# Row maxima of the queries turned on VectorE in 32x32 blocks instead of on TensorE

### Which function is being tuned?

```python
def layer(x):                       # x: 8 x 512 x 128, one sequence of 512 tokens per core
    x = x + 0.5 * ffn(layernorm(x)) # 8 experts, F = 512, weighted by two softmaxes of the router
    x = x + attn(layernorm(x))
    return x + 0.5 * ffn(layernorm(x))

def attn(x):                        # 16 heads of width 8
    q, k, v = heads(x @ Wqkv + bqkv)
    logits = q @ k.T * 8 ** -0.5
    p1, p2 = heads4(x @ W1p), heads4(x @ W2p)
    lines = normalized(pluecker(p1, p2))             # six numbers per token and head
    logits += (lines @ (lines @ J6.T).T) * plucker_scale[head]
    logits = where(causal, -inf, logits)
    return (softmax(logits) @ v) @ Wout + bout
```

### What does the change do?

VectorE turns the maxima of pairs one to seven in 32x32 blocks (`turn_maxima`). A pair's maxima now take 32 columns of `mx`, which is cleared once at the start, so that a turned block holds 32 queries of the eight rows. Four transfers per pair, one for each block of 32 partitions, write them to the queries' row. The last pair is turned on TensorE as before. Two turns of queries and keys and one product with the values stand behind other fills.

```diff
-        mx = sb("mx", [P, NP, 2 * NT])
-        mt = sb("mt", [2 * NT, 2, P], F32R)
+        mx = sb("mx", [P, NP, QUAD])
+        mx_t = sb("mx_t", [P, 2, QUAD])
+        mt = sb("mt", [2 * NT, P], F32R)
...
-        TURNED_SINGLY = {(2, 2): (0, 6), (2, 4): (1, 6), (3, 2): (0, 7), (3, 4): (1, 7)}
+        TURNED_SINGLY = {(2, 2): (0, 6), (2, 5): (1, 6), (3, 1): (0, 7), (3, 4): (1, 7)}
...
-        VALUES = {(2 * g + 4 + s, i): [(g, jt) for jt in js] for g in range(NG - 2) for s, i, js in ((0, 2, (0,)), (0, 5, (1,)), (1, 2, (3, )), (1,4,(2,)))}
+        VALUES = {(2 * g + 4 + s, i): [(g, jt) for jt in js] for g in range(NG - 2) for s, i, js in ((0, 2, (0,)), (1, 0, (1,)), (1, 2, (3,)), (1, 4, (2,)))}
+
+        def m_rows(p):
+
+            return 64 * (p // 2 + 1) - (32 if p == NP - 1 else 0)
...
-            for a in range(NP):
-
-                sp.wait_ge(m_free, FILLS * (a + 1) + (3 if a < NP - 1 else 1))
-                for hh in range(2):
-                    row = qt[HP * hh + K - 1:HP * hh + K, a, :].bitcast(F32)
-                    sp.dma_start(row.rearrange("a (t c) -> a t c", c=P),
-                                 mt[NT * hh:NT * (hh + 1), a % 2, :].bitcast(F32)).then_inc(m_row[a % 2], 16)
+
+            for a in range(NP - 1):
+                sp.wait_ge(m_turned, a + 1)
+                for b in range(P // QUAD):
+                    rows = qt[K - 1:K + HP:HP, a, :].bitcast(F32).rearrange("h (t c) -> h t c", c=P)
+                    sp.dma_start(rows[:, :, QUAD * b:QUAD * (b + 1)],
+                                 mx_t[QUAD * b:QUAD * b + 2 * NT, a % 2, :]).then_inc(m_row[a % 2], 16)
+
+            sp.wait_ge(m_free, FILLS * NP + 1)
+            for hh in range(2):
+                row = qt[HP * hh + K - 1:HP * hh + K, NP - 1, :].bitcast(F32)
+                sp.dma_start(row.rearrange("a (t c) -> a t c", c=P),
+                             mt[NT * hh:NT * (hh + 1), :].bitcast(F32)).then_inc(m_row[(NP - 1) % 2], 16)
...
+            link(nc.vector.memset(mx[:], 0.0))
...
-            def maxima_out(a, m):
-
+            def turn_maxima(a):
+
+                dve.wait_ge(m_free, FILLS * (a + 1))
                 if a >= 2:
-                    dve.wait_ge(m_row[a % 2], 32 * (a // 2))
-                return nc.vector.tensor_copy(mt[:, a % 2, :], m[0:2 * NT, 3 * P:])
+                    dve.wait_ge(m_row[a % 2], m_rows(a - 2))
+                nc.vector.transpose(mx_t[:, a % 2, :], mx[:, a, :]).then_inc(m_turned, 1)
 
             def row_maxima(a):
                 for part, ts in enumerate(((0, 1), (2,), (3,))):
...
                         m = filled()
                         for t in ts:
                             last = row_max(a, hh, t, m, junk[(fills - 1) % 3])
-                        if part == 1 and hh == 0 and a:
-                            last = maxima_out(a - 1, m)
                         last.then_inc(m_free, 1)
+                if a < NP - 1:
+                    turn_maxima(a)
...
-            maxima_out(NP - 1, filled()).then_inc(m_free, 1)
+            nc.vector.tensor_copy(mt[:], filled()[0:2 * NT, 3 * P:]).then_inc(m_free, 1)
...
-                return nc.tensor.transpose(m[0:2 * NT, 3 * P:], mx[:, a, :], ident[:])
+                return nc.tensor.transpose(m[0:2 * NT, 3 * P:], mx[:, a, 0:2 * NT], ident[:])
...
-                if part == 1 and hh == 0 and a:
-                    last = maxima(a - 1, m)
                 last.then_inc(m_full, 1)
...
                 if g == 0:
-                    pe.wait_ge(m_row[p % 2], 32 * (p // 2 + 1))
+                    pe.wait_ge(m_row[p % 2], m_rows(p))
```

More of the change, by code:

```diff
@@ L48, in macaron_block @@
     PROBS = 5 * BANK
+    QUAD = 32
     QSCALE = float(DH) ** -0.5
@@ L227, in macaron_block @@
         m_free = sem("m_free")
+        m_turned = sem("m_turned")
         s_full = sem("s_full")
@@ L447, in _ @@
             for i in range(2):
-                sp.wait_ge(m_row[i], 32 * NP // 2)
+                sp.wait_ge(m_row[i], m_rows(NP - 2 + i))
         CONST_IDENT, CONSTS = 3, 5 + 3 * NT + 7
```

### What did one profiled run look like?

The page is one execution under the profiler, slowest core; times in us unless marked ns, Lnnn a source line. Parts: engine busy times, 40 slices in busy tenths (PEclk is TensorE's granted clock), DMA queues, the critical chain, the costliest instruction groups (busy, mean ns, idle before and its releaser), DMA issues.

```text
span 214.7 us, 3422 instructions; the slowest of 8 cores (211.0 to 214.7 us)
## 1 busy us (share of the span) xinstructions
PE 206.9 (96%) x1115; PEld 151.9 (71%) x1115; DVE 151.1 (70%) x408; ACT 142.5 (66%) x271; POOL 99.6 (46%) x130
## 2 busy tenths in 40 slices
PE   5999997999999999999999999999999999999994
PEld 1577885888888888467655545677788888888884
DVE  2778538676676897998999943649568676767681
ACT  2498674767776664599977685357767776766651
POOL 5107566975754934261234352200437755764420
PEclk9999999999999999999999999999999999999999
DMA  3994059928500000000000000530037800000001
GB/s 70 294 269 150 6 130 293 308 54 264 159 23 0 0 0 3 2 2 4 1 1 1 4 3 3 170 123 3 3 75 298 297 20 0 0 0 0 0 3 49
DMA packets 16497, 16.55 MB, mean 77 GB/s; under 512 B 2016, under 2 KB 10848, under 8 KB 16480
## 3 DMA queue, kind: packets, MB, share of 16 engines
q1 hardware_dynamic: 16192, 16.33, 25.5%
q10 hardware_dynamic: 288, 0.01, 0.1%
HBM read 16.01 MB, written 0.29 MB: 76 GB/s over the span
## 4 chain that ended last, share of the span: by engine, by line
PE 78%; DVE 9%; DMA 6%; ACT 3%; issue 1%; POOL 1%; SPq 0%; ACTq 0%
PE psum L1147 19%; PE psum L1148 18%; PE psum L1149 18%; PE psum L1364 5%; PE psum L1405 4%; PE psum L1334 3%; DMA shared<-cw_dram 3%; PE psum L1387 3%; DMA x_sb<-in_L_attn_x 2%; DMA cw_dram<-cw_rows 2%; PE psum L1285 2%; PE psum L1437 1%; DVE qt L879 1%; DVE junk L1074 1%; PE psum L1417 1%
## 5 line engine op out<-in xcount | busy, mean ns | idle before, releaser
L875 DVE TENSOR_TENSOR psum<-psum,shared 128x512 f32<-128x512 f32 x62 | 43.1, 698 | 32.3 <-ACT shared L629 32.2
L629 ACT ACTIVATE shared<-psum 128x512 f32<-128x512 f32 x62 | 37.0, 600 | 35.5 <-PE psum L1149 35.5
L1147 PE MATMUL psum<-xt_hi,w_hi 128*128 128x512 f32 x126 | 50.0, 397 | 0.0
L1148 PE MATMUL psum<-xt_lo,w_hi 128*128 128x512 f32 x126 | 49.7, 395 | 0.0
L1149 PE MATMUL psum<-xt_hi,w_lo 128*128 128x512 f32 x126 | 49.7, 394 | 0.0
L879 DVE TENSOR_TENSOR qt<-psum,qt 128x512 fp32r<-128x512 f32 x62 | 42.2, 681 | 0.2 <-ACT qt L636 0.2
L485 POOL TENSOR_TENSOR w_lo<-w_raw,w_hi 128x512 fp32r<-128x512 f32 x21 | 27.1, 1294 | 30.9 <-ACT w_hi L672 30.6
L636 ACT CAST qt<-psum 128x512 fp32r<-128x512 f32 x62 | 36.1, 582 | 2.3 <-DVE psum L875 2.2
L491 POOL TENSOR_TENSOR shared<-shared 128x512 f32<-128x512 f32 x14 | 18.1, 1292 | 25.6 <-DVE shared L915 25.5
L1147 PE MATMUL psum<-qt,w_hi 128*128 128x512 f32 (+1 forms) x72 | 27.5, 382 | 1.4 <-DVE qt L879 1.4
L1147 PEld LDWEIGHTS psum<-xt_hi,w_hi 128*128 128x128 f32 x126 | 23.8, 189 | 6.3 <-issue 0.4
(11 more groups left out here) (178 smaller groups left out, 293.6 us busy)
## 6 DMA issues: line engine op xcount, KB each, us to landing
shared<-cw_dram SPq DMA_DIRECT2D x16, 256.0 KB, 7.3
w_raw<-in_L_ffn_w_gate SPq DMA_DIRECT2D x8, 256.0 KB, 5.6
w_raw<-in_L_ffn_w_up SPq DMA_DIRECT2D x8, 256.0 KB, 5.5
w_raw<-in_L_ffn_w_down SPq DMA_DIRECT2D x8, 256.0 KB, 7.1
kcat<-in_L_ffn_w_gate SPq DMA_DIRECT2D x6, 256.0 KB, 5.9
kcat<-in_L_ffn_w_up SPq DMA_DIRECT2D x6, 256.0 KB, 6.0
kcat<-in_L_ffn_w_down SPq DMA_DIRECT2D x6, 256.0 KB, 7.8
x_sb<-in_L_attn_x SPq DMA_DIRECT2D x2, 128.0 KB, 3.3
```

Of the source, the lines that this page charges most:

```text
L629: nc.scalar.activation(s_buf[:, f % 2, :], gate(n, f), ACT.Silu).then_inc(silu_done, 1)
L875: nc.vector.tensor_tensor(up(n, f), up(n, f), s_buf[:, f % 2, :], ALU.mult).then_inc(h_done, 1)
L1147: nc.tensor.matmul(o, a_hi, b_hi, start=start, stop=False)
L1148: nc.tensor.matmul(o, a_hi, b_lo, start=False, stop=False)
```

### What were the times without the change?

| | |
|---|---|
| time, median of 3 runs | 216.12 us (215.89 to 216.41) |
| the profiled execution | 216.78 us, span 214.7 us on its slowest core (others 211.0 to 214.3) |
| busy in the span | PE 206.9 us (96%), DVE 151.1 us (70%), ACT 142.5 us (66%), POOL 99.6 us (46%) |
| granted clock of TensorE | 1.000 on seven cores, 0.999 on one |
| chain that ended last | PE 78%, DVE 9%, DMA 6%, ACT 3% |

### What happened to the run time?

The kernel now needs 0.6% less time.

The changed kernel took 214.66 us (214.49 to 214.79) against 216.19 us before in the same comparison: a ratio of 0.994, with a 95% interval of 0.9923 to 0.9958. A second comparison of the same two kernels gave 214.95 against 216.36 us, a ratio of 0.9945 (0.9915 to 0.9975).

What follows compares the result with a forecast made beforehand. The prediction took TensorE as the bound, with VectorE close behind. Of at most 1.2 us given back by TensorE, half was estimated to survive, 0.5 to 0.6 us, giving 215.6 us, range 214.8 to 216.5.

Steps and rivals of the forecast that it cites:

- The price of a turn on TensorE: Row-maxima stretch: each small turn of maxima removed from TensorE takes 0.20 us of the chain; six give at most 1.2 us.
- VectorE eats half of the gain: Row-maxima stretch: VectorE has 0.25 to 0.5 us spare per 5 us, so 0.5 to 0.6 us of TensorE's gain survives.
- The price of VectorE's turn: Row-maxima stretch: a 128x32 block turn costs VectorE 0.25 to 0.3 us with its wait, against about 0.2 us removed.
- The other side: Row maxima: VectorE becomes the bound, seven turns add 0.2 us each, 216.9 us, less some TensorE gain 216.6; slower 0.20.
- The moved places: Moved turns of pairs six and seven and moved product with the values: only shift work within TensorE, no gain counted.
- the clearing: Start of VectorE's program: the cleared half of the maxima is set while VectorE waits for the tokens, so costs nothing.
- The transfers: Four per pair start half a pair earlier than the two did, are read over a pair later, and cost nothing.

### Why the prediction had the limiting engine right and several terms wrong

The forecast was a gain of 0.5 us, to 215.6 us, out of 1.2 us given back by TensorE. The direction was right. Measured were 214.66 us in one comparison and 214.95 us in another, gains of 1.5 and 1.4 us, almost three times the forecast. Of the two times one lies 0.14 us under the low end of the range, 214.8 us, and the other 0.15 us above it. That a time so near the edge can still fall in the range is in part luck, as errors of both signs stand in the sum: TensorE's turns were worth 0.9 us and not 1.2, the loss on VectorE did not happen, and the places and the part outside the span were put at nothing.

**The main cause.** This is the largest part of the gain, 0.8 us. TensorE no longer turns the maxima of seven pairs. The attention, from the first turn of queries to the first turn of the joined outputs, went from 43.5 to 42.7 us on every core, and TensorE's busy time in it from 43.10 to 42.30 us. With those seven turns put back on TensorE, unread and beside VectorE's, the attention took 43.6 to 43.7 us and the kernel 215.81 us. So TensorE's work on the turns is most of what the stretch got shorter by, and TensorE bounds it, as the prediction said. The steps add up: with the moved places alone the attention took 0.4 to 0.5 us more than before, with VectorE's copies out of the bank replaced by its own turns and their transfers 0.3 us less than that, and with TensorE's seven turns gone another 0.9 us less, 0.7 to 0.8 us in all.

**The price of a turn on TensorE.** It was read as 0.20 us of the chain of waits that ended last, and six of them as at most 1.2 us; the seventh turn that goes was left at nothing. Put back, seven cost 0.9 us, 0.13 us each. A piece of the chain is what one operation holds of it; it is not always what the chain shrinks by when the operation goes, since other waits can then come last.

**The step that failed: VectorE eats half of the gain.** The prediction held that VectorE, with 0.25 to 0.5 us to spare in 5, had too little room for its new turns, so that only half of the 1.2 us would come through. The half was an estimate with no sum behind it. The price of VectorE's turn was right: 0.25 to 0.3 us with its wait was forecast, 0.25 to 0.28 us were read. That it reaches the end was wrong. With VectorE's seven turns left out altogether the attention still took 42.7 us. VectorE had 34.4 us of work in the 43.5 us before, and with its turns left out it waited 1.6 us for TensorE's row logits, against 0.3 us with them. A busy share of 4.7 us in 5 in one window did not make VectorE the next limit. Why 0.8 and not 1.2 to 1.4 us came through is open: it isn't VectorE's turns. The weight loads of the row logits waited 5.8 us for VectorE's maxima to free a bank after the change and 4.0 us before. But they also waited 5.4 us with VectorE's turns left out and an attention of 42.7 us, and 5.3 us with TensorE's turns put back and one of 43.6 us, so this wait does not follow the length of the stretch and does not settle it.

**The other side.** For the case that VectorE takes over as the bound, the prediction priced a turn at 0.2 us more than the copy that it replaces, seven times, and wrote 216.9 us. Seven times 0.2 us on 216.1 us are 217.5 us. It did not matter, since VectorE did not take over.

**The moved places.** The prediction said that putting two turns of queries and keys and one product with the values behind other fills only shifts work within TensorE, and put it at nothing. With the change but with the old places the attention took 42.9 to 43.0 us, so they are worth 0.2 us. In the kernel before they cost 0.4 to 0.5 us. A place was good or bad only together with the work in the fills beside it.

**The term that was missing: the clearing.** The prediction said that clearing the table costs nothing, as VectorE waits for the tokens then. It even gave time back outside the span, which is the part of an execution's time that lies outside the first to last instruction of its slowest core. The kernel before with the clearing alone spent 1.81 us there, against 2.10 us; with the wider tiles alone it spent 2.11 us. Every kernel with the clearing lay at 1.7 to 1.8 us in the median, every kernel without it at 2.1 us. That is 0.3 us of the gain, for which the profile, being the span, has no row. Why one more instruction does this was not found, and the whole times of the two kernels before with a clearing, 215.95 beside 216.18 us and 216.00 beside 216.28 us, fit it without showing it by their intervals.

**The transfers** cost nothing that shows, as predicted: no wait in the attention names them.

**The sum.** 0.8 us in the attention and 0.3 us outside the span are 1.1 us. The other 0.3 to 0.4 us of the measured gain lie within the intervals (0.5 to 1.8 us by the second comparison), and the two waits of 3.5 and 3.9 us for the routing weights in the profile before show how a slowest core can differ by chance. No run ties this rest to the change.

### What carries over to other kernels?

Price what an operation costs an engine and whether that engine's time reaches the end in two separate steps, and test the second by leaving the work out: VectorE, busy for 4.74 of 5 us in a window before, still had room for 1 us of turns, and leaving them out gave nothing, as TensorE ended last. When a load goes away beside work with fixed places, try those places again: here the same move was worth 0.2 us with the load gone and a loss of 0.4 to 0.5 us while it was there. Compare the stretch that was changed, core by core, since here it repeated to 0.1 us where the times of whole runs scattered by 0.5 us, and look at the time outside the span too.

### What did the runs show of the hardware?

- The part of an execution's time outside the first to last instruction of its slowest core fell from 2.10 to 1.81 us with one more instruction, a clearing of 128x64 elements, at the start of VectorE's program and a wait for it. Wider tiles alone left it at 2.11 us.
- A turn of 128x32 float32 elements on VectorE from SBUF to SBUF took 211 ns, and the next operation started 0.14 us behind its start. The turn of 128x8 on TensorE took 273 ns and held 0.20 us of the chain; seven of them put back lengthened the stretch by 0.9 us.
- A turn that waits for VectorE's own last write started 0.11 to 0.12 us behind the accumulator read ahead of it, where 46 of 53 maxima for which no wait is named started in the same hundredth of a microsecond. No run leaves the wait out alone, so its price of about 0.1 us is read off starts. The Trainium skill, "VectorE: DVE Perf Modes", under "The DRAIN you can't avoid", reports that a semaphore after each of eight copies cost nothing extra. The operations here are others and VectorE also waits for the semaphore; for this case the measured starts decide.
- Four transfers of 1 KB per pair, each 506 ns of SyncE's queue to issue, in the place of two of 2 KB, 573 ns each, are named by no wait of the attention.
